# Attention block over 16 images: x loaded a second time as channels by tokens, and the batch loop written out

## The edit

A second input holds x as channels by tokens for each batch (made on the host from x). Its parts of 128 channels by 512 tokens are loaded into three buffers; ScalarE copies the high part from there and GpSimd subtracts for the low part, in slots -17 to -12. The transposes of x on TensorE, with their copies and subtractions from PSUM on ScalarE and VectorE, are gone. The loop over the batches is gone: each engine's program is written out for all 16, and PSUM banks go round in the order of the whole program. The weights come in four parts with a semaphore each; TensorE begins v, q and k of the first batch when the parts that they need are split, and the bias of v goes through w_out in slot 0, in the bank of the product with v. The constant minus_block is replaced by the identity and a factor of -1.

```diff
-X_SLOTS, Y_SLOTS, O_SLOTS, HI_SLOTS, LO_SLOTS = 2, 3, 3, 4, 2
+X_SLOTS, Y_SLOTS, O_SLOTS, HI_SLOTS, LO_SLOTS = 3, 3, 3, 4, 2
+W_PARTS, X_PARTS = 4, HALVES * CH_TILES
...
-X_TRANSPOSE_SLOT = (-17, -16, -15, -13, -12, -12, -11, -10)
+
+X_SPLIT_SLOT = (-17, -17, -16, -15, -14, -14, -13, -12)
...
-V_SLOT = ((-14, -13, -9, -6, -5, -4, -3, -1), (11, 15, 18, 20, 23, 26, 28, 31))
+V_SLOT = ((-13, -12, -9, -6, -5, -4, -3, -1), (11, 15, 18, 20, 23, 26, 28, 31))
...
+SLOTS = [(g, [b for b in range(BATCH) if FIRST_SLOT <= g - STEPS * b <= LAST_SLOT + 2])
+         for g in range(FIRST_SLOT, STEPS * (BATCH - 1) + LAST_SLOT + 3)]
...
+        def weight_part(part, c):
+
+            if part < 3:
+                return wqkv_hi[:, c, part * HALF:(part + 1) * HALF], wqkv_lo[:, c, part * HALF:(part + 1) * HALF]
+            return wout_hi[:, c, :], wout_lo[:, c, :]
+
+        def stage_slot(part, c):
+            return (part * CH_TILES + c) % TOKEN_TILES
+
+        def x_part(n):
+            half, c = divmod(n, CH_TILES)
+            cols = slice(half * HALF, (half + 1) * HALF)
+            return xT_hi[:, c, cols], xT_lo[:, c, cols]
+
+        def x_free(engine, b, n):
+
+            if b > 0:
+                wait_work(engine, ready, b - 1, ("qk", HEADS - 1, n // CH_TILES))
+
+        def x_number(b, n):
+            return b * X_PARTS + n
...
+            def weight_loads(part):
+                for c in range(CH_TILES):
+                    slot = stage_slot(part, c)
+                    if part >= 2:
+
+                        sp.wait_ge(w_lo_done, (part - 2) * CH_TILES + c + 1)
+                    src = w_view[:, c, part * HALF:(part + 1) * HALF] if part < 3 else wo_view[:, c, :]
+                    sp.dma_start(stage[:, slot, :], src).then_inc(weights_in[part], 16)
+
+            def x_load(b, n):
+                if b > 0 or n >= X_SLOTS:
+
+                    wait(sp, x_lo_done, x_number(b, n) - X_SLOTS + 1)
+                half, c = divmod(n, CH_TILES)
+                slot = x_number(b, n) % X_SLOTS
+                sp.dma_start(x_in[:, slot, :], xT[b, c * P:(c + 1) * P, half * HALF:(half + 1) * HALF]).then_inc(x_loaded[slot], 16)
+
+            weight_loads(0)
+            for n in range(X_SLOTS):
+                x_load(0, n)
+            weight_loads(1)
...
+            for n in range(X_SLOTS, X_PARTS):
+                x_load(0, n)
+            weight_loads(2)
+            weight_loads(3)
...
-            for t in range(X_SLOTS):
-                x_load(0, t)
-            sp.wait_ge(w_lo_done, 8)
-            for c in range(CH_TILES):
-                sp.dma_start(stage[:, c, :], w_view[:, c, 2 * HALF:3 * HALF]).then_inc(weights_in, 16)
-                sp.dma_start(stage[:, 4 + c, :], wo_view[:, c, :]).then_inc(weights_in, 16)
...
+                    for n in x_splits_of_slot(c):
+
+                        ahead = x_number(b, n) + X_SLOTS
+                        if X_PARTS <= ahead < BATCH * X_PARTS:
+                            x_load(*divmod(ahead, X_PARTS))
...
+            def x_lo(b, n):
+                wait(pool, x_hi_done, x_number(b, n) + 1)
+                hi, lo = x_part(n)
+                nc.gpsimd.tensor_tensor(lo, x_in[:, x_number(b, n) % X_SLOTS, :], hi.bitcast(f32),
+                                        ALU.subtract).then_inc(x_lo_done, 1)
...
+            for n in range(X_PARTS):
+                x_lo(0, n)
+            for g, batches in SLOTS:
+                if is_step(g) and on_pool(g):
+                    step_lo(g)
+                for b in batches:
+                    if b > 0:
+                        for n in x_splits_of_slot(g - STEPS * b):
+                            x_lo(b, n)
+                    for t in range(TOKEN_TILES):
+                        if Y_BIAS_SLOT[t] == g - STEPS * b:
+                            y_bias(b, t)
...
-            pe.wait_ge(w_lo_done, 2 * TOKEN_TILES + CH_TILES)
+            pe.wait_ge(consts_ready, 2)
             pe.wait_ge(fixed_ready, 1)
-            for c in range(CH_TILES):
-                cols = slice(c * P, (c + 1) * P)
-                nc.tensor.matmul(psum[:, FILL_BANKS[0], :], bias_hi[:, cols], wout_hi[:, c, :], start=c == 0, stop=False)
-                nc.tensor.matmul(psum[:, FILL_BANKS[0], :], bias_hi[:, cols], wout_lo[:, c, :], start=False, stop=False)
-                last = nc.tensor.matmul(psum[:, FILL_BANKS[0], :], bias_lo[:, cols], wout_hi[:, c, :], start=False,
-                                        stop=c == CH_TILES - 1)
-            last.then_inc(bias_product, 1)
-            pe.wait_ge(bias_ready, 1)
...
+            def bias_through_w_out():
+
+                pe.wait_ge(bias_split, CH_TILES)
+                for c in range(CH_TILES):
+                    nc.tensor.matmul(psum[:, PV_BANK, :], bias_hi[:, c, :], wout_hi[:, c, :], start=c == 0, stop=False)
+                    nc.tensor.matmul(psum[:, PV_BANK, :], bias_hi[:, c, :], wout_lo[:, c, :], start=False, stop=False)
+                    last = nc.tensor.matmul(psum[:, PV_BANK, :], bias_lo[:, c, :], wout_hi[:, c, :], start=False,
+                                            stop=c == CH_TILES - 1)
+                last.then_inc(bias_product, 1)
+                pe.wait_ge(bias_ready, 1)
...
+            def weights_for(w):
+
+                last_col = {"qk": w[1] * QKV + 2 * DIM, "v": (w[1] + 1) * V_GROUP * QKV}
+                return -(-last_col[w[0]] // HALF) if w[0] in last_col else W_PARTS
+
+            def fill(b, w, first, last):
                 if first == 0:
-                    claim(i, r, w)
-                    source = {"qk": ("x_transpose", 4 * w[-1] + 3), "v": ("x_transpose", w[-1]),
-                              "project": ("o_transpose", w[-1])}[w[0]]
-                    wait_work(pe, done, i, r, source)
+                    claim(b, w)
+                    if b == 0:
+                        wait(pe, w_lo_done, CH_TILES * weights_for(w))
+                    if w[0] == "project":
+                        wait_work(pe, done, b, ("o_transpose", w[1]))
+                    else:
+                        half = w[2] if w[0] == "qk" else w[2] // Q_TILES
+                        wait(pe, x_lo_done, x_number(b, CH_TILES * (half + 1)))
...
-                if w[0] == "x_transpose":
-                    wait_for(pe, x_loaded[t % X_SLOTS], i, TOKEN_TILES // X_SLOTS * 16,
-                             16 * (TOKEN_TILES // X_SLOTS * r + t // X_SLOTS + 1))
-                    src = x_in[:, t % X_SLOTS, :]
-                else:
-                    wait_for(pe, o_ready, i, UNITS, UNITS * r + UNITS - 1 + t // Q_TILES)
-                    src = o_heads[:, t, :]
...
-            run(0, "first")
-            with pe.Fori(0, BATCH - 1) as i:
-                run(i, "loop")
-            run(BATCH - 1, "last")
+            for g, batches in SLOTS:
+                for b in batches:
+                    for w in ring_early(g - STEPS * b):
+                        ring(b, w)
+                for b in batches:
+                    for w in transposes_of_slot(g - STEPS * b):
+                        transpose(b, w)
+                for b in batches:
+                    for piece in fills_of_slot(g - STEPS * b):
+                        fill(b, *piece)
+                if is_step(g + 1):
+                    step_scores(g + 1)
+                for b in batches:
+                    for w in ring_late(g - STEPS * b):
+                        ring(b, w)
+                if g == 0:
+                    bias_through_w_out()
+                if is_step(g - 1):
+                    step_pv(g - 1)
...
+            def x_hi(b, n):
+                x_free(act, b, n)
+                slot = x_number(b, n) % X_SLOTS
+                act.wait_ge(x_loaded[slot], 16 * (x_number(b, n) // X_SLOTS + 1))
+                nc.scalar.copy(x_part(n)[0], x_in[:, slot, :]).then_inc(x_hi_done, 1)
+
+            for part in range(W_PARTS):
+                act.wait_ge(weights_in[part], 16 * CH_TILES)
+                for c in range(CH_TILES):
+                    nc.scalar.copy(weight_part(part, c)[0], stage[:, stage_slot(part, c), :]).then_inc(w_hi_done, 1)
+                if part < HALVES:
+                    for c in range(CH_TILES):
+                        x_hi(0, part * CH_TILES + c)
...
+                            v_hi(b, w)
+                for b in batches:
+                    if b > 0:
+                        for n in x_splits_of_slot(g - STEPS * b):
+                            x_hi(b, n)
...
+            for part in range(W_PARTS):
+                for c in range(CH_TILES):
+                    dve.wait_ge(w_hi_done, part * CH_TILES + c + 1)
+                    hi, lo = weight_part(part, c)
+                    nc.vector.tensor_tensor(lo, stage[:, stage_slot(part, c), :], hi.bitcast(f32), ALU.subtract).then_inc(w_lo_done, 1)
...
+            def bias_of_output():
+                dve.wait_ge(bias_product, 1)
```

(186 more changed lines are left out.)

275 lines of the change are left out of this document (60 added, 215 removed).

## The computation

```python
x = ft.reshape(B, N, C)                       # 16, 1024, 512; float32
qkv = x @ w_qkv + b_qkv                       # 8 heads, (q, k, v) of 64 each
qkv = qkv.reshape(B, N, N_HEADS, 3 * D_HEAD)
q, k, v = jnp.split(qkv, 3, axis=-1)
attn = jnp.einsum('bxhd,byhd->bxyh', q, k) * SCALE
attn = jax.nn.softmax(attn, axis=2)
res = jnp.einsum('bxyh,byhd->bxhd', attn, v)
res = res.reshape(B, N, N_HEADS * D_HEAD)
res = res @ w_out + b_out
res = res + x
```

## The kernel as it stood

| | |
|---|---|
| time, median of 3 runs (lowest to highest) | 4081.72 us (4079.73 to 4084.62) |
| time of the profiled execution | 4080.68 us |
| its span | 4078.8 us, 107629 instructions |
| TensorE matmuls busy | 3913.3 us (96%) |
| ScalarE busy | 3040.8 us (75%) |
| VectorE busy | 2749.6 us (67%) |
| GpSimd busy | 1807.6 us (44%) |
| mean granted TensorE clock | 0.991 of full |

### Its profile

The page is one execution under the profiler, slowest core; times in us unless marked ns, Lnnn a source line. Parts: engine busy times, 40 slices in busy tenths (PEclk is TensorE's granted clock), DMA queues, the critical chain, the costliest instruction groups (busy, mean ns, idle before and its releaser), DMA issues.

```text
span 4078.8 us, 107629 instructions
## 1 busy us (share of the span) xinstructions
PE 3913.3 (96%) x39692; PEld 3220.8 (79%) x39692; DVE 2749.6 (67%) x4507; ACT 3040.8 (75%) x5141; POOL 1807.6 (44%) x904
## 2 busy tenths in 40 slices
PE   5999999999999999999999999999999999999998
PEld 4878788787887878788787887878878788787886
DVE  4776666666676666666666676666766666666665
ACT  4887777777777777777777777777777777777775
POOL 1444444444444444444444444444444444444444
PEclk9999999999999999999999999999999999999999
DMA  2011111111111111121110211112111121111111
GB/s 80 22 48 45 41 56 27 46 48 49 48 27 50 42 54 45 25 58 35 54 45 23 66 30 51 46 30 63 27 49 48 32 63 25 50 45 48 43 27 50
DMA packets 100858, 179.94 MB, mean 44 GB/s; under 512 B 16192, under 2 KB 16192, under 8 KB 100288
## 3 DMA queue, kind: packets, MB, share of 16 engines
q1 hardware_dynamic: 100288, 172.29, 15.3%
HBM read 71.57 MB, written 33.55 MB: 26 GB/s over the span
## 4 chain that ended last, share of the span: by engine, by line
PE 90%; DVE 3%; issue 3%; ACT 3%; DMA 2%; POOL 0%; SPq 0%; ACTq 0%; DVEq 0%; POOLq 0%
PE psum L479 35%; PE psum L504 13%; PE psum L536 11%; PE psum L538 11%; PE psum L558 6%; PE psum L562 6%; PE psum L560 5%; PE psum L494 3%; DMA x_in<-in_x 1%; DVE q_shift L728 1%; ACT p_hi L642 1%; DVE max_parts L742 1%; ACT k_lo_hi L624 1%; PE psum L512 1%; ACT q_hi_hi L622 1%
## 5 line engine op out<-in xcount | busy, mean ns | idle before, releaser
L399 POOL TENSOR_TENSOR p_lo<-p_full,p_hi 128x1024 f16<-128x1024 f32 x768 | 1646.1, 2143 | 2155.1 <-ACT p_hi L642 2048.9
L641 ACT ACTIVATE p_full<-psum,prob_bias 128x512 f32<-128x512 f32 x2048 | 1422.8, 695 | 680.5 <-PE psum L538 661.1
L742 DVE TENSOR_REDUCE max_parts<-psum 128x1 f32<-128x512 f32 x2048 | 1380.1, 687 | 779.4 <-PE psum L504 770.2
L642 ACT ACTIVATE p_hi<-psum,prob_bias 128x512 f16<-128x512 f32 x2048 | 1417.4, 692 | 17.2 <-issue 17.2
L558 PEld LDWEIGHTS psum<-v_parts,p_hi 128*128 128x128 f16 x8192 | 743.6, 98 | 243.2 <-issue 187.7
L504 PE MATMUL psum<-k_lo_hi,q_hi_hi 128*128 128x512 f32 x2048 | 853.9, 437 | 71.4 <-issue 49.5
L558 PE MATMUL psum<-v_parts,p_hi 128*128 128x65 f16 x8192 | 859.4, 193 | 4.7 <-ACT p_hi L642 2.7
L560 PE MATMUL psum<-v_parts,p_hi 128*128 128x64 f16 x8192 | 852.7, 192 | 0.0
L562 PE MATMUL psum<-v_parts,p_lo 128*128 128x65 f16 x8192 | 849.7, 194 | 0.0
L536 PE MATMUL psum<-q_hi_hi,k_lo_hi 128*128 128x512 f32 x2048 | 811.8, 396 | 7.1 <-ACT p_hi L642 5.9
L538 PE MATMUL psum<-q_shift,k_shift 128*128 128x512 f32 x2048 | 804.8, 393 | 0.0
(11 more groups left out here) (63 smaller groups left out, 4773.9 us busy)
## 6 DMA issues: line engine op xcount, KB each, us to landing
x_in<-in_x SPq DMA_DIRECT2D x128, 256.0 KB, 2.8
q_hi_hi<-q_hi_hi SPq DMA_DIRECT2D x256, 128.0 KB, 2.2
k_shift<-k_lo_hi SPq DMA_DIRECT2D x256, 128.0 KB, 2.3
y_tile<-in_x SPq DMA_DIRECT2D x128, 256.0 KB, 2.8
result<-y_tile SPq DMA_DIRECT2D x128, 256.0 KB, 2.0
o_heads<-in_L_conv_w_qkv SPq DMA_DIRECT2D x12, 256.0 KB, 4.1
o_heads<-in_L_conv_w_out SPq DMA_DIRECT2D x4, 256.0 KB, 4.4
out_bias<-in_L_conv_b_out SPq DMA_DIRECT2D x1, 256.0 KB, 4.9
```

The costliest lines, as they stand in the source:

```text
L399: nc.gpsimd.tensor_tensor(p_lo[:, g % LO_SLOTS, :, :], p_full[:, g % 2, :, :], p_hi[:, g % HI_SLOTS, :, :], ALU.subtract).then_inc(p_lo_re ...
L641: nc.scalar.activation(p_full[:, s % 2, n, :], scores(s, n), ACT.Exp, scale=SCALE, bias=prob_bias[:, :])
L642: nc.scalar.activation(p_hi[:, s % HI_SLOTS, n, :], scores(s, n), ACT.Exp, scale=SCALE, bias=prob_bias[:, :]).then_inc(exp_done, 1)
L742: nc.vector.reduce_max(max_parts[:, u % 2, q_tile, k_half:k_half + 1], bank(w), AX.X).then_inc(done["row_max"], 1)
```

## Forecast, written ahead of the run

The prediction took TensorE, busy for 96% of the span, to bound the kernel. Its terms, 70 + 53 + 22 - 15 + 20 = 150 us saved, gave 3932 us, range 3900 to 3965 us.

## Measured

Faster: a run takes 3.8% less time than it did.

| | before | after |
|---|---|---|
| time, median of 4 runs each | 4080.72 us (4077.0 to 4084.62) | 3923.83 us (3922.59 to 3924.84) |
| ratio to before | | 0.9615, 95% interval 0.9599 to 0.9632 |
| span of the profiled execution | 4078.8 us | 3920.8 us |
| TensorE busy | 3913.3 us (96%) | 3823.5 us (98%) |
| VectorE busy | 2749.6 us | 2663.7 us |

157 us went; the forecast was 150 us and 3932 us. The waits of TensorE over the whole span of the kernel after (total us, times, longest) answer to the earlier trace rows. Lines have moved: L513 is the row maximum's matmul (L504 before), L494 the projection matmuls (L479 before), and the transposes of x have no row any more.

A forecast was written before the change was run, and what follows sets the result against it.

The forecast's parts named there:

- loop written out: Each loop iteration: TensorE stands 3.2 us for issue, then half-clock matmuls add 1.4 us; 15 x 4.6, about 70 us go.
- transposes, TensorE's own work: Four transposes of a token tile cost TensorE 0.44 us; eight such per batch, in 15 batches 53 us go.
- waits around them, less what comes back: Transposes' waits for the bank behind q_shift and for x_in: 22 us go; 15 us taken back for ScalarE's split work.
- start, less the bias product: TensorE starts at about 30 us, not 42.70, and eight transposes go: 24 us, less 4 us for bias product: 20 us.
- the clumped copies: Split's first half on ScalarE, in six slots where it is 88% busy, behind three-buffer loads: 15 us back, 1 a batch.
- The strongest way to a slower end: Straight code runs out of fetched instructions many times a batch; ScalarE, awaiting x, holds exponentials: about 4110 us; slower 0.03.

## Looking back

### Why the prediction was right, and where its terms were off

**The outcome and its main cause.** The kernel went from 4080.72 to 3923.83 us, 157 us less. Half of that is the loop. With the loop over the batches written out and nothing else changed, the kernel before took 3997.51 us beside 4074.89 us: 77.4 us less. With three batches in the loop's body, which leaves 4 jumps back of 14, it took 4023.99 us: 50.9 us for ten jumps. The second cause is that TensorE no longer transposes x: 512 bare transposes put back into the kernel after took it from 3923.83 to 3970.95 us, 47.1 us. The start gave 18.5 us, the end 5.5 us.

**The sum, term by term**, with the traces' 158.0 us (from 4078.8 to 3920.8 us) as the total:

| term | forecast | measured |
|---|---|---|
| loop written out | 70 | 81.9 by the traces, 77.4 by the medians |
| transposes, TensorE's own work | 53 | 52.5 |
| waits around them, less what comes back | 22 - 15 = 7 | 3.3 |
| start, less the bias product | 24 - 4 = 20 | 18.5 - 3.7 = 14.8 |
| tail | 0 | 5.5 |
| sum | 150 | 158.0 |

**The loop: mechanism right, price too low.** The forecast took one stall of 3.2 us and 1.4 us at half the clock for each of 15 iterations. The trace has 14 stalls, not 15, of 3.4 us in the mean; the matmuls behind the one that was read for the forecast (it ends at 1985.90 us), at a granted clock of 0.50, start 0.58 us and then 0.43 us apart where they start 0.31 us and 0.23 us apart in the written-out kernel, which is 0.27 + 6 x 0.2 = 1.5 us. That makes 4.9 us for this jump, but the jumps are not alike. The twenty exponentials around each take 2.7 to 6.9 us longer than the same twenty in the kernel with its loop written out, 77.5 us for the 14, 5.5 us in the mean. Behind two jumps the granted clock stays at 1.00, and they cost 2.7 and 3.6 us; behind five it is back from 0.50 within 4.0 us of the first matmul, and they cost 4.9 to 5.4 us; behind seven it takes 5.2 to 6.1 us, and they cost 5.8 to 6.9 us. So the term that was too small is what follows the stall, the half clock above all: 2.2 us a jump in the mean (5.5 less the stall of 3.4), where 1.4 us was forecast. This differs between executions too: seven of the kernel before, with mean granted clocks of 0.991 to 0.994, took 4072.86 to 4079.14 us, the lower clocks mostly the longer times. By the medians the price of a jump comes out as 5.1 us from the ten that were taken away and as 5.5 us from all 14 (77.4 us). The other 4.4 us of the 81.9 lie between the jumps; the waits for x_in there, 5.8 us before and 2.5 us with the loop written out, are most of them. The jump's stall agrees with the Trainium skill, page "Runtime: NRT & Kernel Launch", section "Instruction fetch mechanics", by which a taken branch to a target outside the instructions that are held ready has to wait until a DMA has fetched it; the traces show the wait and that it goes with the jump, not the fetch itself.

**The transposes: right.** Four transposes were put at 0.44 us of TensorE's time. Put back bare, 120 groups of four raised its busy time between the first and the last exponential from 3766.7 to 3819.2 us: 52.5 us, 0.44 us for four. The stretch itself grew by only 46.2 us, 0.385 us for four, since 6.4 us of the work fell into the smaller waits for v_parts, which shrank from 11.0 to 4.6 us.

**The waits: what goes was sized right, what comes back was put too low, and the reason for it does not hold for most of it.** From first to last exponential the kernel after is 52.1 us shorter than the one with the loop alone written out (3877.3 and 3825.2 us); with the 3.7 us of the bias product that moved into this stretch, the transposes' going brought 55.8 us, 3.3 us more than their 52.5 us of work. The forecast had 7 us. Its first half held: the waits for q_shift and for x_in ahead of the transposes, 19.3 and 2.5 us in this stretch, are gone, 21.8 us where 22 were forecast. So some 18.5 us came back, and not 15. The forecast gave as the reason the copies of x on ScalarE, eight in six slots. ScalarE is indeed busy for 9.97 and 9.96 us of two windows of 10 us at the turn between batches, and TensorE, busy for 9.45 and 9.44 us, loses 1.1 us there. But a wait for p_hi of about 0.5 us a batch was there before the change too, elsewhere in the batch (7.2 us with the loop written out, 8.1 us after), and the largest wait that is new, 11.0 us in 15 for v_parts (VectorE has to move v out of a PSUM bank before TensorE may fill it again), comes 50 us behind these windows, where ScalarE is busy for 7.38 us of 10. The short waits for issue grew from 17.0 to 22.2 us as well. This step of the forecast, that the clumped copies are what gives the time back, is thus not borne out for most of it; whether the new order of the PSUM banks or the new order of work on ScalarE and VectorE makes the wait for v_parts, no run takes apart. GpSimd, too, is full at the turn, for 10 us, but it ends less than 0.2 us of TensorE's waits in the whole span.

**The start: 5 us too much.** The first exponential moved from 77.6 to 59.1 us, 18.5 us where 24 were forecast; the bias product cost 3.7 us in its new place (its twelve matmuls and a wait of 0.8 us), where 4 were forecast. With TensorE held back until all weights were split, the first exponential came at 62.2 us, and the trace of that one run splits the gain in three. The projections begin at 32.22 us there and began at 42.70 us before: 10.5 us (the forecast had about 30 us, so 13 us). From there to the first exponential it is 30.0 us in place of 34.9 us: the five of the eight transposes that lay behind the first projection, with their waits for x, gave 4.9 us. The forecast had 11 us for all eight on top of the earlier beginning, though three of them lay ahead of it; this is the part that was too big. Beginning with the first weights gives the last 3.1 us, as little as the forecast held: TensorE starts at 19.98 us, does two v tiles and waits 8.3 us, since VectorE and ScalarE split all weights before they empty a bank.

**The tail: left out.** Behind the last exponential the kernel before took 42.0 us, with its loop written out 42.1 us, and the kernel after 36.5 us. Before, the chain of waits went from TensorE's transpose through ScalarE and VectorE and back twice among the last projections, at 4059.21 and at 4064.11 us; the first of them:

```profile
4059.21 0.45 PE psum L494 x4
4059.68 0.59 ACT oT_hi L614
4060.30 0.70 DVE oT_lo L710
4061.05 3.06 PE psum L479 x12
```

After, the last three output tiles are one piece of the chain:

```profile
3908.98 8.51 PE psum L494 x36
```

The loop needed banks that repeat from batch to batch; written out, PSUM banks go round in the program's own order, and transposes and projections alternate. That this is the reason was read from the chain and not run by itself; the loop alone written out, with the old banks, shows that the tail does not come from the loop's jumps.

**The strongest way to a slower end did not come.** Straight code did not run out of instructions: the longest wait for issue is 0.5 us in both written-out kernels, and TensorE is busy for 98% of the span.

### What to carry to other kernels

In a kernel whose bottleneck engine is over 95% busy, look for waits that come once per iteration and that no engine or DMA releases: here each jump back cost 3.4 us of stall and from nothing to over 3 us of half clock behind it, 2% of the time with all 14, and three batches in the body already got two thirds of it. Read several jumps and not one before you price them. Work taken off the full engine gave its whole length (52.5 us), but of the waits that went with it, 21.8 us, most came back under other names. Put back, the same work cost only 46.2 us, as a part of it fell into waits: an engine's busy time and what its removal gives are two numbers. Price the beginning and the end by their own chains: both terms missed here, by 5 us each.

### What the runs showed of the hardware that was not expected

- A subtraction of 128x1024 on VectorE takes 1.23 to 1.28 us, and 3.79 us when it meets three subtractions of 128x512 that run back to back on GpSimd; where GpSimd gave way, its three took 4.78 us in place of 3.80 us. The Trainium skill, page "SBUF — State Buffer", section "Who interferes with whom", has it that a VectorE instruction with two SBUF inputs contends with a GpSimd instruction that reads SBUF, and that the order of issue decides who blocks. The trace agrees on the first: in one case VectorE is held and GpSimd is not, in the other GpSimd is held for 1 us in the second of its three. On the order the traces decide nothing, as VectorE's record starts 1.10 to 1.12 us behind the first of the three where it is held, and 1.08 to 1.12 us behind it in the kernel after, where it is not. VectorE was held until all three had gone through, not only the one under way. One kernel that differs from the kernel after only by a wait before its first matmul had this in 6 of 15 turns, and in each of them TensorE then waited 0.96 to 0.98 us for VectorE and the turn took 1.5 us longer; from first to last exponential it took 3837.0 us in place of 3825.2 us.
- After a stall of 3.2 us with 0.10 us of matmuls in a window of 2 us, TensorE was granted 0.50 of its clock (1.2 GHz) in the next window, and seven starts of matmuls later they were again 0.23 us apart, as at 2.4 GHz. The same jump in the same kernel had other outcomes: after a stall of 3.26 us the clock did not fall, and after one of 3.57 us ten starts in a row came 0.43 us apart. With stalls of 3.1 to 3.7 us, the 14 jumps of one execution cost from 2.7 to 6.9 us.
